# Two of sixteen images through all eight experts in place of the sorted tiles, and the sorted tiles written out one by one from the last image's steps on

**Profile.** One profiled execution on the slowest core, in us unless ns is written; L12 is line 12 of the kernel. 1 busy time (PEld: TensorE's weight loads), 2 busy tenths in 40 slices (PEclk: granted clock), 3 DMA queues, 4 the chain that ended last, 5 costly groups with the idle time before them and its releaser, 6 DMA issues.

```text
span 2151.3 us, 38002 instructions
## 1 busy us (share of the span) xinstructions
PE 1758.0 (82%) x11303; PEld 868.0 (40%) x11304; DVE 1333.0 (62%) x3558; ACT 1125.5 (52%) x2026; POOL 1342.4 (62%) x1231
## 2 busy tenths in 40 slices
PE   5999998999989899998999989985257767777644
PEld 2232333333333333333333333333246656665532
DVE  5666886777867778686776867754423333333335
ACT  2565655656555565555655556563134445444432
POOL 1665576868768687677877768775545555555520
PEclk8999998989989999899999989897578888889865
DMA  2220220302122030220302212010433333222259
GB/s 67 60 60 10 60 58 34 83 19 76 37 58 80 16 85 21 74 72 22 86 16 79 54 42 75 8 40 32 125 89 116 119 114 113 76 78 74 78 160 320
DMA packets 130822, 155.19 MB, mean 72 GB/s; under 512 B 19678, under 2 KB 93170, under 8 KB 130688
## 3 DMA queue, kind: packets, MB, share of 16 engines
q1 hardware_dynamic: 113408, 117.76, 19.9%
q0 software_dynamic: 16896, 35.69, 5.0%
q10 hardware_dynamic: 384, 0.00, 0.0%
HBM read 65.03 MB, written 55.84 MB: 56 GB/s over the span
## 4 chain that ended last, share of the span: by engine, by line
PE 53%; issue 14%; ACT 7%; DVE 7%; another core or an unknown queue 7%; POOL 6%; SPq 4%; DMA 1%; DVEq 1%; POOLq 0%; ACTq 0%
PE psum L1634 9%; PE psum L1693 9%; PE psum L1668 7%; PE psum L1759 5%; PE psum L1746 4%; PE psum L1615 3%; PE psum L1481 3%; PE psum L1518 2%; DVE rowmax L1249 2%; PE psum L1637 2%; POOL probs L655 2%; PE psum L1552 2%; PE psum L1531 1%; ACT probs L924 1%
## 5 line engine op out<-in xcount | busy, mean ns | idle before, releaser
L1249 DVE TENSOR_REDUCE rowmax<-psum 128x1 f32<-128x512 f32 x992 | 653.2, 682 | 292.0 <-PE psum L1693 269.0
L1693 PE MATMUL psum<-arena 128*128 128x512 bf16 x992 | 369.5, 397 | 68.7 <-DVE rowmax L1249 61.2
L854 ACT ACTIVATE arena<-psum 128x1024 f32<-128x1024 f32 x256 | 254.0, 1022 | 182.8 <-PE psum L1637 163.5
L854 ACT ACTIVATE probs<-psum 128x1024 f32<-128x1024 f32 x256 | 253.4, 1021 | 158.2 <-PE psum L1637 141.6
L641 POOL DMA_INDIRECT sorted_scratch<-rows,slot_idx x256 | 250.4, 978 | 121.8 <-issue 63.3
L1634 PE MATMUL psum<-qk 32*128 32x512 f32 x2048 | 302.5, 661 | 16.9 <-ACT arena L854 8.0
L1693 PEld LDWEIGHTS psum<-arena 128*128 128x128 bf16 x992 | 91.1, 101 | 491.3 <-DVE rowmax L1249 331.7
L1759 PE MATMUL psum<-probs 128*128 x1088 | 182.0, 321 | 99.1 <-ACT probs L924 99.0
L655 POOL TENSOR_TENSOR probs<-probs 128x512 f32<-128x512 f32 x172 | 218.7, 1272 | 27.3 <-PE psum L1668 16.1
L655 POOL TENSOR_TENSOR arena<-arena 128x512 f32<-128x512 f32 x172 | 218.8, 1272 | 22.0 <-PE psum L1668 10.1
L1759 PEld LDWEIGHTS psum<-probs 128*128 128x128 f32 x1088 | 169.9, 230 | 128.5 <-issue 121.9
(11 more groups left out here) (209 smaller groups left out, 2802.4 us busy)
## 6 DMA issues: line engine op xcount, KB each, us to landing
arena<-part SPq DMA_DIRECT2D x256, 128.0 KB, 3.5
qk<-sorted_scratch SPq DMA_DIRECT2D x136, 144.0 KB
probs<-y_scratch SPq DMA_DIRECT2D x64, 256.0 KB, 4.9
x_in<-in_x_dram SPq DMA_DIRECT2D x16, 512.0 KB, 3.5
x_res<-in_x_dram SPq DMA_DIRECT2D x16, 512.0 KB
t_scratch<-t SPq DMA_DIRECT2D x16, 512.0 KB
arena<-t_scratch SPq DMA_DIRECT2D x8, 1024.0 KB
out_dram<-probs SPq DMA_DIRECT2D x32, 256.0 KB, 5.3
```

Source lines behind the costliest of these rows:

```text
L854: a.activation(group[:, 2 * i:2 * i + 2, :].rearrange("p s n -> p (s n)"), st_pair[i], ACT.Exp, scale=float(C) ** -0.5).then_inc(exp_done, 1)
L1249: v.tensor_reduce(rowmax[:, half, kh, h, j:j + 1], row_ps[kh][:, :], AX.X, ALU.max)\
L1693: t_.matmul(ps[:, :], qs1[:, par, h, qb * P:(qb + 1) * P], ks1[:, par, h, kh * HALF:(kh + 1) * HALF], start=True, stop=True)\
```

**Starting point.**

| what | us |
|---|---|
| median of 3 runs (lowest, highest) | 2147.5 (2130.61, 2156.39) |
| the profiled execution's own time | 2153.2 |
| span of the profiled execution | 2151.3 |
| mean granted TensorE clock | 0.881 |
| busy PE; DVE; ACT; POOL | 1758.0; 1333.0; 1125.5; 1342.4 |
| busy PE, 1460 to 1520 us | 32.1 |
| busy PE, 1520 to 1560 us | 7.2 |
| first and last start of the up matmuls (L1746) | 1575.7 and 2056.6 |
| DMA share, 2100 to 2120 us | 1.12 |

**Task.**

```python
x = attention_block(x)              # (16, 128, 32, 32): per image 1024 tokens of 128 channels, 4 heads
t = _to_tokens(x)                   # (16, 1024, 128)
t = t + _L1_attn_ref(_ln_t(t), ...) # linear attention, 8 heads of 16
t = t + _L1_ffn_ref(_ln_t(t), ...)
x = _from_tokens(t, x)

def _L1_ffn_ref(x, gate_w, gate_b, W1, b1, W2, b2):
    B, T, D, H, E = (16, 2048, 128, 256, 8)
    xf = x.reshape(-1, D)
    probs = softmax(xf @ gate_w + gate_b)
    top2_vals, top2_idx = top_k(probs, 2)
    cw = zeros((N, E)).at[arange(N)[:, None], top2_idx].add(top2_vals)   # zero but for two experts a token
    for e in range(E):
        h = gelu(xf @ W1[e] + b1[e], approximate=False)
        acc = acc + cw[:, e, None] * (h @ W2[e] + b2[e])
```

**Change tried.** Images 14 and 15 are not sorted. Their rows go through all eight experts in units of 512 tokens and one expert (32 units), and each result is multiplied by the token's weight for that expert, zero for six of eight, and added to `t2`, which stays on the chip for these two images; `b2` comes in by a small matmul with the turned weights. The sorted tiles are 119 in place of 136, written out without a loop. Fifty of them stand in the quarters of the last iterations, from quarter 14 of the one behind the last image's on; the number of iterations is one less. The up and down matmuls of the dense units are issued half a unit at a time (66 slots): 17 slots every fourth tile step from step 55 on, 49 beside the last loop. The weighting of a tile stands two steps behind its up matmul, not one. The expert weights, the row buffers and the result buffers lie in other memory, and `t2` of the other 14 images is loaded from step 50 on.

```diff
     TOKENS = B * N
     TILE = 2 * P
-    CAP = TOKENS + TILE
+    DENSE = 2
+    ROUTED = B - DENSE
     UNROLL = 8
     DEPTH = 4
-    TILES = -(-(2 * TOKENS // TILE + E - 1) // UNROLL) * UNROLL
-    ROUNDS = TILES // UNROLL
-    SPARE = TILES - 2 * TOKENS // TILE
-    MOST = TOKENS // TILE
+    CAP = ROUTED * N + TILE
+    TILES = 2 * ROUTED * N // TILE + E - 1
+    SPARE = E - 1
+    SORTED_ROWS = E * CAP + SPARE * TILE
+    MOST = ROUTED * N // TILE
+    UNITS = DENSE * 2 * E
     WAT, DAT, ROW = C, C + E, C + 2 * E
...
+    PLACES = ((0, 14), (0, 15), (0, 16), ... , (0, 31), (1, 0), (1, 1), ... , (1, 31))
+
+    def steps_at(q, pair, p):
+
+        return [t for t, place in enumerate(PLACES) if place == (2 * pair + p - B, q)]
+
+    STEPS_IN = len(PLACES)
+    LAST_STEP = TILES + 3
+    DENSE_FROM, DENSE_EVERY = 55, 4
+    Y_BUFFERS, ADD_BEHIND, BEHIND = 6, 3, 4
+    T2_FROM, T2_EVERY = 50, 8
+
+    def dense_slots(step):
+
+        n, left = divmod(step - DENSE_FROM, DENSE_EVERY)
+        return [n] if left == 0 and n >= 0 and step < LAST_STEP else []
+
+    def weights_at(step):
+
+        return [k for k in range(2 * DENSE) if step == DENSE_FROM - 2 * DENSE + k]
+
+    SLOTS_IN = sum(len(dense_slots(t)) for t in range(LAST_STEP))
+
+    def dense_slots_beside(n):
+
+        left, places = 2 * UNITS + 2 - SLOTS_IN, 2 * ROUTED + BEHIND
+        return range(SLOTS_IN + n * left // places, SLOTS_IN + (n + 1) * left // places)
+
+    def unit(d):
+
+        return ROUTED + d // (2 * E), d // E % 2, d % E
+
+    def dense_bank(s):
+
+        return 6 if s < SLOTS_IN or s % 2 == 0 else 5
+
...
+        dense_hid = qk[:, 1, 1, :].rearrange("p (j n) -> p j n", j=HC)
...
+        t2_of = {b: (ring if b in (0, 1, 4, 5) else arena)[:, (b // 4 * 2 + b % 4 if b in (0, 1, 4, 5) else b) * N:][:, 0:N]
+                 .rearrange("p (k c) -> p k c", k=BLK) for b in range(B)}
+        y_in = [[t[:, 4 * c:4 * c + 4, 0:C] for c in (0, 1)]
+                for t in [z, d16, u] + [t_.rearrange("p (k c) -> p k c", c=C)
+                                        for t_ in (zT[:, :], ring[:, 6 * N:7 * N], ring[:, 7 * N:8 * N])]]
+        outT = [v_sb[:, 1, 4 * i:4 * i + 4, :].rearrange("p k c -> p (k c)") for i in (0, 1)]\
...
+                if 2 * pair + p == B:
+                    first_tiles()
...
+            def first_tiles():
+
+                sp.wait_ge(ends_ready, 1)
+                for e in range(E):
+                    end = sp.value_load(region_end[0:1, e:e + 1], min_val=0, max_val=E * CAP)
+                    sp.dma_start(tile_rows(end), pad_rows).then_inc(pads_in, 16)
+                sp.wait_ge(table_step, TABLE_STEPS)
+                sp.wait_ge(pads_in, 16 * (SPARE + 1 + E))
+                for i in range(2):
+                    sp.wait_ge(scattered[i], 32 * BLK * (ROUTED // 2))
+
+                for t in range(DEPTH):
+                    load_rows(t)
+
+            def load_rows(t):
+
+                if t >= TILES:
+                    return
                 if positive(t - DEPTH + 1):
 
                     sp.wait_ge(zT_ps, t - DEPTH + 1)
                     sp.wait_ge(d_tile_ready, t - DEPTH + 1)
-                first = sp.value_load(tile_row[0:1, bass.ds(t, 1)], min_val=0, max_val=E * CAP + (SPARE - 1) * TILE)
-                sp.dma_start(z_rows[i % DEPTH], tile_rows(first)).then_inc(z_loaded[i % DEPTH], 16)
-
...
+            iterations(iteration)
+            for t in range(STEPS_IN, LAST_STEP):
+                step(t)
+            for n in range(2 * ROUTED):
+                load_y(n)
+                if n > BEHIND:
+                    store(n - BEHIND - 1)
+            for n in range(2 * ROUTED - BEHIND - 1, 2 * B):
+                store(n)
...
+            def dense(s):
+
+                s, left = divmod(s - 3, HC)
+                if left or not 0 <= s < UNITS:
+                    return
+                b, half, e = unit(s)
+                dve.wait_ge(dense_y_ps, s + 1)
+                if e == 0:
+                    dve.wait_ge(gate_step, 16 * b + 16)
+                    dve.wait_ge(z2_ready, BLK * b + BLK)
+                if positive(s):
+                    dve.wait_ge(dense_sum_step, 4 * s)
                 for i in range(4):
-                    add_up(r, i)
+                    k = 4 * half + i
+                    home = t2_home(b)[:, k, :]
+                    v.scalar_tensor_tensor(home, bank[7][:, i * P:(i + 1) * P],
+                                           rows[:, b % 2, k, WAT + e:WAT + e + 1], home, ALU.mult, ALU.add)\
+                     .then_inc(dense_sum_step, 1)
+
+            iterations(iteration)
+            for t in range(STEPS_IN, LAST_STEP):
+                step(t)
+            for n in range(2 * ROUTED + BEHIND):
+                for s in dense_slots_beside(n):
+                    dense(s)
+                if 0 <= n - ADD_BEHIND < 2 * ROUTED:
+                    add_up(n - ADD_BEHIND)
...
+            def turn_out(n):
+
+                b, half = n // 2, n % 2
+                if b < ROUTED:
+                    pe.wait_ge(sum_step, 2 * n + 2)
+                    source = y_in[n % Y_BUFFERS][0]
+                else:
+                    pe.wait_ge(dense_sum_step, 4 * E * (n - 2 * ROUTED + 1))
+                    pe.wait_ge(weightsT_ready, n - 2 * ROUTED + 1)
+                    source = t2_home(b)[:, 4 * half:4 * half + 4, :]
 
                 if positive(n - 1):
                     pe.wait_ge(outT_ready, n - 1)
                 for k in range(4):
-                    last = t_.transpose(bank[i % 2][:, k * P:(k + 1) * P], y_in[i][0][:, k, :], ident[:, :])
+                    o = bank[n % 2][:, k * P:(k + 1) * P]
+                    last = t_.transpose(o, source[:, k, :], ident[:, :])
+                    if b >= ROUTED:
+                        last = t_.matmul(o, b2_rows[:, :], weightsT[:, b - ROUTED, half * HALF + k * P:half * HALF + (k + 1) * P],
+                                         start=False, stop=True, skip_group_check=True)
                 last.then_inc(outT_ps, 1)
 
-            for i in range(4):
-                turn_out(0, i)
-            with pe.Fori(1, B // 2) as r:
+            def dense_up(s):
+
+                if s >= 2 * UNITS:
+                    return
+                d, j = divmod(s, HC)
+                b, half, e = unit(d)
+                if s == 0:
+                    pe.wait_ge(weightsT_ready, 2 * DENSE)
+                if dense_bank(s) == 5:
+                    pe.wait_ge(y_sum_ready, TILES)
+                pe.wait_ge(z2T_ready, 2 * b + half + 1)
+
+                if positive(s):
+                    pe.wait_ge(dense_hid_ready, s if dense_bank(s) == dense_bank(s - 1) else s - 1)
+                t_.matmul(bank[dense_bank(s)][:, :], w1[:, e, j * P:(j + 1) * P],
+                          z2T_home(b)[:, half * HALF:(half + 1) * HALF], start=True, stop=True).then_inc(dense_ps, 1)
+
+            def dense_down(s):
+
+                s, left = divmod(s - 2, HC)
+                if left or not 0 <= s < UNITS:
+                    return
+                b, half, e = unit(s)
+                pe.wait_ge(dense_hid_ready, HC * s + HC)
+
+                if positive(s):
+                    pe.wait_ge(dense_sum_step, 4 * s)
                 for i in range(4):
-                    turn_out(r, i)
+                    for j in range(HC):
+                        last = t_.matmul(bank[7][:, i * P:(i + 1) * P],
+                                         dense_hid[:, j, i * P:(i + 1) * P], w2[:, e, j, :],
+                                         start=(j == 0), stop=(j == HC - 1))
+                last.then_inc(dense_y_ps, 1)
+
...
+            def step(t):
+
+                if t == 0:
+                    pe.wait_ge(experts_in, 48)
+                    pe.wait_ge(exp_done, 32 * B)
+                    pe.wait_ge(row_used, 64 * B)
+                    turn_rows(0)
+                turn_rows(t + 1)
+                up(t)
+                down(t - 1)
+                for k in weights_at(t):
+                    turn_weights(k)
+                for s in dense_slots(t):
+                    dense_up(s)
+                    dense_down(s)
+
+            iterations(iteration)
+            pe.wait_ge(pads_in, 16 * (SPARE + 1 + E))
+            for t in range(STEPS_IN, LAST_STEP):
+                step(t)
+            for n in range(2 * ROUTED + BEHIND):
+                for s in dense_slots_beside(n):
+                    dense_up(s)
+                    dense_down(s)
+                if n >= BEHIND:
+                    turn_out(n - BEHIND)
+            for n in range(2 * ROUTED, 2 * B):
+                turn_out(n)
...
+            def weighted(t):
+
+                if not 0 <= t < TILES:
+                    return
                 act.wait_ge(y_sum_ready, t + 1)
                 act.wait_ge(w_tile_ready, t + 1)
 
-                if positive(r):
-                    act.wait_ge(y_scattered[i], 32 * r)
```

(145 more changed lines are left out.)

360 lines of the change are left out of this document (149 added, 211 removed).

**After the run.** The kernel now needs 3.1% less time.

The changed kernel takes 2077.5 us (median of 10 runs, 2061.1 to 2094.3) against 2147.6 us (10 runs of the kernel before, 2130.6 to 2156.4). The ratio is 0.9685, with a 95% interval of 0.9639 to 0.9732: 3% faster. The profiled execution took 2072.6 us, its span is 2070.8 us.

What follows compares the result with a forecast made beforehand. PE was taken as busiest but seldom full, the old last loop as DMA-bound. Tiles start at 1455 us, fifty and the drain's work end at 1655, 235 and 42 us lead to 1932, the last loop's 145 to 2078 us; range 2040 to 2130.

Steps and rivals of the forecast that it cites:

- What was said of the images' stage: Images' stage, before the tiles: nothing changes there.
- The early start: Drain of the last images: tiles start at about 1455 us, when the last image's exponentials are over; fifty done by 1655.
- the 40 us for the drain: Drain: some 40 us of its own PE work, added to fifty tiles at about 3.2 us each.
- the longest idle of PE: Tile stage: PE busy 73.80 of 100 us, its longest idle being for the GELU on ACT.
- a step of slack before the weighting: Tile stage behind the drain: with this slack the other 69 tiles go at 3.4 us each, 235 us.
- The price of the dense units among the tiles: Tile stage: the 8.5 dense units among the other 69 tiles take 42 us.
- that of the last loop: Last loop: 24.5 units at 4.6 us, 113 us, and 32 transposes about 30; with waits 145 us.
- the rest of the tiles: Tile stage behind the drain: the other 69 tiles take 235 us and the units among them 42, to 1932 us.
- the empty stretch: Between the drain and the first tile of the kernel before: 1520 to 1575 us, counted as removed.
- 17 tiles at 3.6 us: Tile stage: 17 tiles removed at the stage's pace of 3.6 us each, 61 us.
- The rival to the prediction: Drain: its serial chain and the tiles hold each other up, 4.6 us a tile; about 2190 us, chance of slower 0.09.
- Its chain of 7.5 us a unit: Dense units, in the slower outcome: up, GELU, down and add run as a chain on one buffer, 7.5 us.

**Why the time fell by 3%, and why the prediction came out right.**

**What was said of the images' stage holds, though the two profiles differ there by 17 us.** The prediction said that nothing changes up to the last image. The last exponential starts at 1462.8 us in the profile before and at 1445.2 us after. But the kernel before with 16 more tiles, whose images' stage is the same code, had it at 1445.7 us, and variants of the changed kernel at 1427.4 to 1456.0. So the 17 us need no cause in the change. The periods of the images go with the clock. Kernel before, two images in a row:

```profile
751.30:837.50 86.20, 79.41 (x580) 30.80 (x576) 68.42 (x165) 54.05 (x82) 66.27 (x58) 1.00 0.21 58
837.50:932.40 94.90, 87.38 (x584) 34.32 (x576) 69.15 (x168) 54.32 (x82) 69.20 (x60) 0.91 0.19 52
```

The same work takes 86.2 us at a mean granted clock of 1.00 and 94.9 us at 0.91, where it was at the lower of its two levels (1.2 of 2.4 GHz) for part of the time. Over all of 60 to 1400 us the mean granted clock was 0.95 in this execution, 0.96 in those of the changed kernel and of the kernel before with 16 more tiles, and 0.98 in that with plain stores, which reached the last exponential first (1427.4 us).

**The main cause: 17 tiles fewer in a stage that goes at 3.4 to 3.6 us a tile with its indirect scatter, 53 us of the 63; the last image's routing, the tile table and the padding are off the path as well (33), and the dense units in the last loop take 32 back.** Behind the last exponential the four terms of the 62.9 us are:

- 52.9 us from the tile stage itself: 480.9 us for 136 tiles before, 428.0 for 119 tiles with all of them behind the drain and 8.5 dense units among them. With 16 more tiles the kernel before took 54.4 us longer in this stage, 3.4 us a tile, so 17 tiles fewer are 58 us, and the 8.5 units take little back: with these units moved out, the stage fell by only 8.1 us.
- 33.4 us (113.1 against 79.7 with no tile in the drain) from what stood between the drain and the first tile and is now done beside the images: routing the last image, the tile table and the padding rows. This is possible since images 14 and 15 put no rows in the sorted regions. In the kernel before, the last gate matmuls ended at 1532.12 us and the first up matmul started at 1575.87, 43.8 us later. In between came the scatter of the last image's rows (POOL, 1546.20 to 1566.39) beside the table (DVE, 1545.41 to 1554.96) and the padding rows (SP, from 1556.01):

```profile
1528.57 3.55 PE L1552 MATMUL psum<-gate_w_sb,z2T 128*128 128x8 f32 x16 [0.78 <-ACT z2T L808]
...
1546.20 0.97 POOL L641 DMA_INDIRECT sorted_scratch<-rows,slot_idx  x1 [9.64 <-DVE slot_idx L1236]
...
1556.01 13.63 SPq L517 DMA_DIRECT2D sorted_scratch<-pad_row  x8
```

  In the changed kernel with no tile in the drain the last gate matmuls end at 1519.87 us and the first up matmul starts at 1526.60, 6.7 us later; the last gate matmuls themselves stand 3.6 us further behind the last exponential there. The chain of waits of the kernel before shows the same stretch. The load of the expert weights (L511) was issued early there; SP then waited 21.63 us for the table, so the weights were not what the tiles waited for last:

```profile
1528.15 5.21 SPq L511
1533.36 21.63 issue
...
1569.27 1.95 DMA sorted_scratch<-pad_row
1573.13 2.21 DMA qk<-sorted_scratch
```

- 8.9 us from the 50 tile steps in the drain. Without them the kernel took 2084.7 us against 2077.5; the intervals of the two ratios overlap.
- minus 32.3 us in the last loop, 94.5 to 126.8 us, which carries 24.5 dense units. With 20 of the 32 units left out it took 101.5 us.

They add up to 62.9. The first rests on the run with 16 more tiles, the third on the run without the early steps, and of the fourth the run with 20 units fewer gives 25.3 us. The second is the difference of two traces and not a run of its own: the order of the last images' work was changed there as well.

**The early start was overrated: of the sum's steps this one was furthest off.** The prediction had the first fifty tiles start at 1455 us, 8 us ahead of the last exponential of the profile before, and take 200 us: 160 for the tiles at 3.2 us each and 40 for the drain's own work. They started 32.7 us behind the last exponential and took 213 us (1478.0 to 1691.1). Without the drain's work among them the same fifty took 174.9 us, 3.5 us each. So the 40 us for the drain were about right (38), while the pace of the tiles and above all their start were not. The head start over a kernel with no tile in the drain is 47.0 us, and 38.1 of it is lost again. With plain stores in place of the scatter the first fifty still took 167.0 us, 3.3 us a tile, where the later ones took 2.4 with the dense units among them; what in the drain slows them is not isolated.

**What bounds the tile stage was read wrongly.** The prediction named the longest idle of PE, "for the GELU on ACT", and gave a step of slack before the weighting 0.2 us a tile. With the slack taken back from step 50 on, the stage took 465.2 us against 466.1: nothing. With plain stores to consecutive rows in place of the indirect scatter, and all else as it was, it took 329.8 us, PE was busy 140.00 of 140 us at full clock behind the drain, and the kernel took 1932.8 us. The wait for the GELU was only where the stall surfaced: ACT itself stood still, its idle put down to "remote", a wait whose end no record of this core explains. The kernel before shows such waits too and had the same pace, 3.6 us a tile (480.9 us for 136 tiles, 428.0 for 119 with all of them behind the drain), so the scatter is likely its limit as well; plain stores were not tried there.

**The price of the dense units among the tiles was too high, 42 us for 8.5; that of the last loop about right in kind.** The prediction took 4.9 us a unit from their PE time. In a stage that PE does not bound they cost 0.95 us each. In the last loop, where PE is busy 20.00 of 20 us at clock 1.00, moving 8.5 units in cost 3.8 us each, near the 4.3 us at full clock. The sum said 145 us for that loop, with 4.6 us for a unit and about 0.9 for a transpose, and it took 126.8 us: a round with both took 4.12 us. Over all 24.5 units that loop grew by 32.3 us, 1.3 us each, as the first of them fill idle time of PE. With 20 of the 32 units left out the kernel took 2039.6 us and DMA bounded the loop again, with a share of 0.92.

**So the total, 2078 against 2077.5 us, is right to the microsecond by luck, through terms that cancel.** Counted against the profiled execution: a later start of the tiles behind the last exponential (+41) and slower first tiles (+13), against cheaper units and the rest of the tiles (253 us in place of 277, -24), a shorter last loop (-18) and an images' stage that happened to be 17.6 us shorter: -6, or 2072 us for a span of 2070.8. That the kernel would gain, and by which pieces (fewer tiles, the empty stretch filled, the units in PE's idle time), was not luck: 17 tiles at 3.6 us, 61 us, came to 58. The rival to the prediction, that drain and tiles would hold each other up at 4.6 us a tile, was as near on that pace as the prediction, which had 4.0 with the drain's work: it was 4.3. Its chain of 7.5 us a unit did not come.

**What to carry to other kernels.**

Before a piece of work is given credit for starting early, ask what it will stand among: fifty tiles in between the last images' work took 38 us longer than the same fifty alone, and of a head start of 47.0 us 8.9 were left. Fewer pieces in a stage with a steady pace bring all of their price (3.4 us a tile). A wait that is put down to the busiest neighbour in a pipeline may be a stall of that neighbour; look at what it waited for in turn. Idle time of PE, in a stage paced by a scatter or by DMA, is where extra matmuls cost least, a quarter of the price (0.95 against 3.8 us a unit) that they had where PE was the limit.

**What the runs showed of the hardware.**

- An indirect scatter of 128 rows of 512 B took POOL 0.97 us, a plain store of the same bytes 0.54 us, and 0.30 us stands between two scatters in a row. Two scatters a tile are 2 x 1.27 = 2.54 us of POOL, yet the pace was 3.4 to 3.6 us, with POOL busy about half of the time. The view by line of the changed kernel (durations in ns, least, median, most), and then of the one with plain stores:

```profile
L803 POOL DMA_INDIRECT y_scratch<-xn,d_tile x120: 966/972/1064, 1490.9 to 1947.8; - x120
```

```profile
L804 POOL DMA_DIRECT2D y_scratch<-xn x120: 537/538/627, 1473.5 to 1791.0; - x120
```

  A scatter that writes nothing, of a tile that holds no token's row, in the kernel before with 16 more tiles, took POOL the same 0.97 us. The Trainium skill, "Perfetto Trace Analysis", section "DMA Instruction — SWDGE (GPSIMD)", says that such a span ends when the descriptors are written, not when the data have moved; this trace agrees. What in the scatter stalls ACT, DVE and PE by 3 to 5 us at a time stays open. It is not the moving of the results, as those tiles, which move none, went at 3.4 us each all the same; between the making of the descriptors and the wait for a free one of the eight result buffers no run decides.
- Between stalls the tiles go at 2.0 us each. Four up matmuls took 1.51 us behind a stall (at 1818.72 us, PE idle for 3.45 us before) and 1.03 us ahead of it (at 1812.27 us). The granted clock was still 1.00 from 1816 to 1818 us, where PE stood idle, 0.82 in the next 2 us and 0.50 in the 2 us behind. Its mean was 0.88 behind the drain, 1.00 with plain stores. With the scatter away the low clock went too, so the stalls did not begin with it. The Trainium skill, "TensorE: Matmul & The Clock Gate", section "HAM oscillation — how this bites in real kernels", describes a clock that goes down over waits and makes the work behind them slow; this trace agrees, with the fall seen just behind the wait.
